# Context attention by batch behind the recurrence's loop, and a shorter front of grouped attention

## The diff under test

Three things are changed. First, the two standalone norms and the context attention block are replaced by a class `cross_attention`, whose steps take one batch each and stand in the recurrence's own block, behind (and at three places inside) its loop; the order in each engine's queue is fixed by hand. The constants are cast at the head of the recurrence's VectorE queue. Second, in grouped attention the classes' ends are read straight from PSUM, copied to 128 columns, turned by two TensorE transposes and reduced by VectorE, in place of a copy, and GpSimd's reduction over partitions; the division of the registers' softmax goes from GpSimd to ScalarE, ahead of the pipeline. Third, the class rows go from SBUF straight into the stacks (8 loads a quad in place of 4 from DRAM), and the parts of batches 1 to 3 are written between the maxima loads in place of all ahead of them.

```diff
@@ recurrence: TensorE, in and behind the loop
+                    if n == CONTEXT_KEYS_AT:
+                        cross.keys(pe)
+                    if n in CROSS_CENTER_AT:
+                        cross.center(pe, CROSS_CENTER_AT[n])
+                cross.mean(pe, 0)
                 center(B - 1)
+                cross.mean(pe, 1)
+                cross.center(pe, 2)
                 mean(B - 1)
+                cross.queries(pe, 0)
+                cross.queries(pe, 1)
+                cross.mean(pe, 2)
+                cross.scores(pe, 0)
+                cross.scores(pe, 1)
                 output(B - 1)
+                cross.queries(pe, 2)
+                cross.turn(pe, 0)
+                cross.center(pe, 3)
+                cross.scores(pe, 2)
+                cross.mean(pe, 3)
+                cross.attend(pe, 0)
+                cross.turn(pe, 1)
+                cross.turn(pe, 2)
+                cross.next_center(pe, 0)
+                cross.queries(pe, 3)
+                cross.attend(pe, 1)
+                cross.scores(pe, 3)
+                cross.next_mean(pe, 0)
+                cross.next_center(pe, 1)
+                cross.attend(pe, 2)
+                cross.turn(pe, 3)
+                cross.next_mean(pe, 1)
+                cross.attend(pe, 3)
+                cross.next_center(pe, 2)
+                cross.next_center(pe, 3)
+                cross.next_mean(pe, 2)
+                cross.next_mean(pe, 3)
@@ recurrence: ScalarE, behind the loop; root is Ln and Exp
+                    square_centered(b)
+                    inverse_root(b)
+                cross.copy_keys(act)
+                cross.square(act, 0)
+                cross.square(act, 1)
+                cross.root(act, 0)
+                square_centered(B - 1)
+                cross.root(act, 1)
+                cross.square(act, 2)
+                inverse_root(B - 1)
+                cross.copy_queries(act, 0)
+                cross.copy_queries(act, 1)
+                cross.root(act, 2)
+                cross.exp(act, 0)
+                cross.copy_queries(act, 2)
+                cross.copy_turned(act, 0)
+                cross.exp(act, 1)
+                cross.square(act, 3)
+                cross.exp(act, 2)
+                cross.root(act, 3)
+                cross.copy_turned(act, 1)
+                cross.copy_turned(act, 2)
+                cross.next_square(act, 0)
+                cross.copy_queries(act, 3)
+                cross.exp(act, 3)
+                cross.next_root(act, 0)
+                cross.next_square(act, 1)
+                cross.copy_turned(act, 3)
+                cross.next_root(act, 1)
+                cross.next_square(act, 2)
+                cross.next_square(act, 3)
+                cross.next_root(act, 2)
+                cross.next_root(act, 3)
@@ recurrence: VectorE
                         add(B - 1)
                     if n in TAKE_AT:
                         take(TAKE_AT[n])
+                cross.scale(dve, 0)
+                cross.scale(dve, 1)
                 gate(B - 1)
+                cross.lower(dve, 0)
+                cross.scale(dve, 2)
+                cross.weigh(dve, 0)
                 take(B - 1)
...
+                cross.lower(dve, 1)
+                cross.weigh(dve, 1)
+                cross.lower(dve, 2)
+                cross.weigh(dve, 2)
+                cross.add(dve, 0)
+                cross.scale(dve, 3)
+                cross.add(dve, 1)
+                cross.lower(dve, 3)
+                cross.weigh(dve, 3)
+                cross.next_scale(dve, 0)
+                cross.add(dve, 2)
+                cross.add(dve, 3)
+                cross.next_scale(dve, 1)
+                cross.next_scale(dve, 2)
+                cross.next_scale(dve, 3)
@@ context attention: one batch a step (new class, cut)
+class cross_attention:
...
+    def center(self, pe, b):
+        if b < 2:
+            pe.wait_ge(self.scanned, self.scans)
+        pe.wait_ge(self.added_x, b + 1)
+        if b == 2:
+            pe.wait_ge(self.added_heads, B)
+        self.nc.tensor.matmul(self.even(b), self.g.c("center"), self.x(b), start=True, stop=True)\
+            .then_inc(self.centered, 1)
...
+    def turn(self, pe, b):
+        pe.wait_ge(self.weighed, b + 1)
+        for t in range(QT):
+            last = self.nc.tensor.transpose(self.odd(b)[0:LC, bass.ts(t, 128)], self.p[:, QT * b + t, :],
+                                            self.g.c("ident"))
+        last.then_inc(self.turned, 1)
+    def attend(self, pe, b):
+        pe.wait_ge(self.pt_ready, b + 1)
+        self.nc.tensor.matmul(self.even(b), self.g.ctx[:, b, :], self.pt[:, b, :], start=True, stop=True)\
+            .then_inc(self.attended, 1)
+    def next_center(self, pe, b):
+        pe.wait_ge(self.added, b + 1)
+        self.nc.tensor.matmul(self.odd(b), self.g.c("center"), self.x(b), start=True, stop=True)\
+            .then_inc(self.n_centered, 1)
...
+    def add(self, dve, b):
+        dve.wait_ge(self.attended, b + 1)
+        self.nc.vector.tensor_tensor(self.x(b), self.even(b), self.x(b), ALU.add).then_inc(self.added, 1)
...
@@ attention_stage: SyncE
-            LOADS = 4 + (4 if classes else 0)
+            LOADS = 4 + (8 if classes else 0)
...
-                                sp.dma_start(stack[64 * par + TERM_ROWS:64 * par + KS, at, :, :],
-                                             classes[2 * s:2 * s + 2, b, :].unsqueeze(1).broadcast_to([2, 2, T]))\
-                                    .then_inc(stack_loaded[at], 16)
+                                for pr in range(2):
+                                    sp.dma_start(stack[64 * par + TERM_ROWS:64 * par + KS, at, pr, :],
+                                                 front.class_rows(b, s)).then_inc(stack_loaded[at], 16)
...
                     load_stack(0)
                     if front:
-                        front.store_classes(sp)
+                        sp.wait_ge(front.rows_made, 6)
+                        load_classes(0)
                     write_quad(2)
                     load_stack(1)
                     if front:
-                        front.wait_stored(sp)
-                        load_classes(0)
                         load_classes(1)
                     write_quad(3)
                     for u in range(2, NBUF):
                         load_stack(u)
                         if classes:
                             load_classes(u)
-                    for b in range(1, B):
-                        write_parts(b)
                     for u in range(1, QUADS):
+                        if u < B:
+                            write_parts(u)
                         load_maxima(u)
                         if u + NBUF - 1 < QUADS:
                             load_stack(u + NBUF - 1)
@@ grouped_front
             last.then_inc(self.v_made, 1)
+            if b == 1:
+                pe.wait_ge(self.widened, 1)
+                for n in range(2):
+                    last = nc.tensor.transpose(g.ps[:, 1, bass.ts(n, 128)], self.ends_wide[:, n, :], g.c("ident"))
+                last.then_inc(self.ends_turned, 1)
         pe.wait_ge(self.ones_set, 1)
         pe.wait_ge(self.rows_made, 6)
         for b in range(B):
...
                                  scale=self.SCALE, accum_out=self.total[:, b:b + 1]).then_inc(self.exped, 1)
+        for b in range(B):
+            act.wait_ge(self.inverted, b + 1)
+            nc.scalar.activation(self.p[:, b, :], self.p[:, b, :], ACT.Identity, scale=self.total[:, b:b + 1])\
+                .then_inc(self.averaged, 1)
     def registers_act(self, act, step):
...
         divide(3)
+        copy_key(2)
+        copy_key(3)
         dve.wait_ge(self.compared, 1)
         sim, rows, span, ends_all = self.sim, self.rows, self.span, self.ends_all
-        nc.vector.tensor_copy(sim[:, :], g.ps[:, 0, :]).then_inc(self.ended, 1)
-        dve.wait_ge(self.ended, 1)
-        nc.vector.tensor_reduce(self.ends[:, 0:1], sim[:, REG:T], AX.X, ALU.min, negate=True).then_inc(self.ended, 1)
-        nc.vector.tensor_reduce(self.ends[:, 1:2], sim[:, REG:T], AX.X, ALU.max).then_inc(self.ended, 1)
-        copy_key(2)
+        nc.vector.tensor_reduce(self.ends[:, 0:1], g.ps[:, 0, REG:T], AX.X, ALU.min, negate=True)\
+            .then_inc(self.ended, 1)
+        nc.vector.tensor_reduce(self.ends[:, 1:2], g.ps[:, 0, REG:T], AX.X, ALU.max).then_inc(self.ended, 1)
+        dve.wait_ge(self.ended, 2)
+        nc.vector.tensor_copy(self.ends_wide[:, :, :], self.ends[:, :].unsqueeze(2).broadcast_to([128, 2, 128]))\
+            .then_inc(self.widened, 1)
+        dve.wait_ge(self.ends_turned, 1)
+        nc.vector.tensor_reduce(ends_all[:, :], g.ps[:, 1, 0:256].rearrange("p (n k) -> p n k", n=2), AX.X, ALU.max)\
+            .then_inc(self.gathered, 1)
         dve.wait_ge(self.gathered, 1)
         nc.vector.tensor_tensor(span[:, :], ends_all[:, 0:1], ends_all[:, 1:2], ALU.add).then_inc(self.step, 1)
```

(189 more changed lines are left out.)

29 lines of the change are left out of this document (13 added, 16 removed).

## The computation

```python
x = x + rwkv6(layernorm(x))                      # recurrence: per-head norm, gate, output matmul W_o
q = layernorm(x) @ Wq.T + bq                     # context attention, 32 context rows a batch
k = ctx @ Wk.T + bk
x = x + softmax(q @ k.T / 32) @ ctx
x = x + ffn(layernorm(x))                        # dense attention, FFN and experts
...                                              # relative attention, latent attention
q, k, v = layernorm(x) @ W_qkv                   # grouped attention, 16 heads of 8
sim = (qg_n * q_n).sum(-1).mean(-1)              # per token, over the 507 tokens that are no registers
sim = (sim - sim.min()) / (sim.max() - sim.min())    # min and max over the tokens of all four batches
pos = sim > 0.9                                  # a token's class; it attends to its own class alone
x = x + attention_by_class(q, k, v, pos) @ W_proj + b_proj
```

## Where the time went without the edit

| | before |
|---|---|
| median of 3 runs | 1265.61 us (1259.9 to 1265.61) |
| profiled execution | 1263.1 us, span 1261.4 us |
| PE busy | 1117.4 us (89%) |
| DVE busy | 804.6 us (64%) |
| ACT busy | 741.0 us (59%) |
| POOL busy | 346.0 us (27%) |

### Its profile

How to read it: one execution, slowest core, us unless ns; L and a number is a source line. 1 busy time by engine, 2 the same in 40 slices (tenths; PEclk the granted TensorE clock), 3 DMA queues, 4 the chain that set the end, 5 groups by cost and what they waited for, 6 DMA issues and landing times. The chain is left out here.

```text
span 1261.4 us, 35646 instructions
## 1 busy us (share of the span) xinstructions
PE 1117.4 (89%) x14748; PEld 568.3 (45%) x14748; DVE 804.6 (64%) x1296; ACT 741.0 (59%) x1459; POOL 346.0 (27%) x673
## 2 busy tenths in 40 slices
PE   6997779888889999689999999999978786899996
PEld 2442344333324443256766766766745333222221
DVE  4894246877753333147777776776735555999985
ACT  5312363777744444356676776766745372799994
POOL 0552021333325433134323233332304333100000
PEclk9998676999999999799999999999999996899999
DMA  4000016111014330160021021010010004311100
GB/s 192 1 0 1 0 46 219 41 47 47 16 36 101 72 62 1 53 117 8 8 15 13 8 18 10 8 12 7 8 10 1 1 11 137 127 47 42 41 16 34
DMA packets 134479, 51.61 MB, mean 41 GB/s; under 512 B 103904, under 2 KB 126448, under 8 KB 133680
## 3 DMA queue, kind: packets, MB, share of 16 engines
q1 hardware_dynamic: 134284, 49.32, 16.5%
q10 hardware_dynamic: 36, 0.02, 0.0%
HBM read 33.12 MB, written 15.81 MB: 39 GB/s over the span
## 5 line engine op out<-in xcount | busy, mean ns | idle before, releaser
L2230 DVE TENSOR_REDUCE re_nmax<-ps 128x1 f32<-128x512 f32 x256 | 158.9, 683 | 88.3 <-PE ps L1998 88.3
L2141 ACT ACTIVATE normed<-ps,re_nmax 128x512 f32<-128x512 f32 x256 | 158.8, 688 | 89.6 <-DVE re_nmax L2230 89.6
L2019 PE MATMUL ps<-const,normed 128*128 128x128 f32 x1024 | 145.1, 281 | 7.8 <-ACT normed L2141 5.0
L1049 DVE TENSOR_REDUCE ga_nmax<-ps 128x2 f32<-128x1024 f32 x128 | 147.1, 1216 | 6.8 <-PE ps L805 6.8
L953 ACT ACTIVATE ga_pt<-ps 128x512 f32<-128x512 f32 x256 | 139.2, 598 | 16.3 <-PE ps L841 15.4
L2019 PEld LDWEIGHTS ps<-const,normed 128*128 128x128 f32 x1024 | 108.8, 141 | 36.3 <-ACT normed L2141 24.7
L1049 DVE TENSOR_REDUCE da_nmax<-ps 128x2 f32<-128x256 f32 (+3 forms) x128 | 101.9, 819 | 33.4 <-PE ps L816 32.5
L953 ACT ACTIVATE da_pt<-ps 128x512 f32<-128x512 f32 (+3 forms) x256 | 96.9, 436 | 44.0 <-PE ps L841 41.8
L1479 DVE TENSOR_TENSOR ex_u<-ps,ex_s 128x512 f32<-128x512 f32 x48 | 32.8, 690 | 98.7 <-PE ps L1344 75.8
L2147 ACT ACTIVATE re_pT<-ps 128x512 f32<-128x512 f32 x128 | 76.3, 597 | 28.4 <-PE ps L2019 20.6
L2250 DVE COPY re_pT<-ps 128x512 f32<-128x512 f32 x128 | 82.2, 684 | 10.8 <-PE ps L2019 10.1
(11 more groups left out here) (395 smaller groups left out, 2007.3 us busy)
## 6 DMA issues: line engine op xcount, KB each, us to landing
ex_gates<-gates_scratch SPq DMA_DIRECT2D x4, 2048.0 KB, 14.6
da_qst<-da_stacks SPq DMA_DIRECT2D x32, 96.0 KB, 2.2
da_kst<-da_stacks SPq DMA_DIRECT2D x32, 96.0 KB, 2.3
ga_qst<-ga_stacks SPq DMA_DIRECT2D x32, 96.0 KB
ga_kst<-ga_stacks SPq DMA_DIRECT2D x32, 96.0 KB
da_stacks<-da_qkparts SPq DMA_DIRECT2D x6, 384.0 KB, 3.3
ga_stacks<-ga_qkparts SPq DMA_DIRECT2D x6, 384.0 KB, 2.9
weights<-in_weights SPq DMA_DIRECT2D x1, 2048.0 KB, 7.5
```

What stands on the lines that cost most here:

```text
L1049: nc.vector.tensor_reduce(nmax[:, u % 2, :, pr, qt], g.ps[:, 2 * (step % S_GROUPS):2 * (step % S_GROUPS) + 2, 0:keys_of(qt)], AX.X, ALU.ma ...
L2019: last = nc.tensor.transpose(g.ps[:, bank_of("tile", s, idx), bass.ts(kt, 128)], p[:, QUAD_ORDER[idx], bass.ts(kt, 128)], g.c("ident"))
L2141: nc.scalar.activation(p[:, QUAD_ORDER[idx], :], g.ps[:, S_BANK + QUAD_ORDER[idx], :], ACT.Exp, bias=nmax[:, s % 2, idx:idx + 1]).then_inc ...
L2230: nc.vector.tensor_reduce(nmax[:, s % 2, idx:idx + 1], g.ps[:, S_BANK + quad, :], AX.X, ALU.max, negate=True).then_inc(maxed, 1)
```

## Forecast, written ahead of the run

TensorE was taken to bound the fused stretch, 34 us at full clock plus some 7 us of waits. From 1265.6 us, 28 for that stretch and 8 for grouped attention came off: 1229.6, predicted 1229.5 us, range 1218 to 1246.

## Measured

Run time went down by 2.5%.

The changed kernel takes 1233.03 us (median of 4 runs, 1232.45 to 1235.94) against 1265.44 us (4 runs, 1259.9 to 1265.61) for the kernel before: ratio 0.9753, 95% interval 0.9719 to 0.9786. The profiled execution has a span of 1230.7 us, before 1261.4 us.

What follows compares the result with a forecast made beforehand.

Steps and rivals of the forecast that it cites:

- Fused stretch: Between the recurrence's last scan and the next block: overlapping batches' steps cuts 69 us to 41, a gain of 28.
- The term for the waits: Between last scan and next block: batch 3's norm start and Ln, Exp and scaling after the last matmul leave some 7 us.
- the assumption of full speed: Between last scan and next block: TensorE's busy times, scaled by granted clock, total 34 us at full clock.
- the prediction's worst case: Between last scan and next block: clock stays at 0.63, TensorE needs 54 us, total gain falls to some 16 us.
- Earlier start of the scores: Front of grouped attention: transposes give the ends about 4 us earlier, direct loads skip DRAM; 7 us saved together.
- The doubled class loads are small and lie under: Grouped attention's pipeline: the doubled class loads are small and hidden under it; no time was added for them.
- the steady pipeline keeps its rate: Grouped attention's pipeline: its rate stays the same, so no gain or loss was counted.
- the spread of the writes and the registers' division: Grouped attention: spreading the parts' writes and dividing on ScalarE give back or add perhaps 1 us more.
- The slower outcome: Fused stretch gains nothing and grouped attention's maxima come late, ending at 1277 us; chance of slower 0.03.
- Queue orders that make TensorE wait for later batches: Fused stretch: hand-fixed orders make TensorE wait behind later batches' steps again and again, so the stretch gains nothing.
- The other half: Grouped attention: eight class loads and the parts' writes delay each quad's maxima by about 0.7 us in sixteen quads.

## Afterwards

### Why the prediction was right in the total and wrong in one step

The predicted time was 1229.5 us (range 1218 to 1246); measured 1233.03 us. That the two lie within 4 us is in part luck, as the errors of the steps below have opposite signs.

**Fused stretch: right, a little too small.** The step said that TensorE's work, 34 us at full clock, bounds the stretch, and that 7 us of waits stay, so 69 us become 41, a gain of 28. In the trace TensorE is busy 33.4 us and 3.6 us of waits stay: 37.0 us, a gain of 32.3. The term for the waits was mis-sized, 7 for 3.6. The recurrence's tail of batch 3 no longer stands alone, as other batches' norms and queries lie in its gaps. **This stretch is the main cause of the measured gain**: the kernel with this part alone, grouped attention put back as it was, took 1232.35 us against 1261.74 us for the kernel before on the same chip, a ratio of 0.9763 where the whole change has 0.9753.

**The clock: the assumption of full speed held in this stretch, and it was itself a result of the change.** Before, the granted clock was 0.72 in the mean of the stretch, with TensorE busy for 48.0 of 69.3 us; after, it was 0.99, with TensorE busy for 33.4 of 37.0 us. 0.5 is the level of 1.2 GHz, 1.0 that of 2.4 GHz. The Trainium skill, in "TensorE: Matmul & The Clock Gate", section "What's actually happening", says that the clock is set by how busy the array has been recently; the traces of this case agree. With the same steps in one block but one step at a time over all batches the stretch took 52.2 us at clocks of 0.74 to 0.88, with TensorE busy for 41.4 us. So the prediction's worst case, a clock that stays low, belonged to a kernel that still leaves TensorE waiting.

**Earlier start of the scores: right in kind, 6.0 us for 7.** The step said that turning the ends by TensorE and loading the class rows directly would save 7 us. The ends reach the next step 1.4 us after their reduction, before 5.2 us, and the pipeline's first exponential comes 6.0 us earlier, counted from the front's first copy of q (54.0 us, before 60.0). In this trace the rest is held back by the class loads: SyncE needs 5.0 us to issue the first eight, and TensorE, done with the registers' matmuls 7.9 us earlier than before, waits 3.0 us for the last of them where it waited 1.1. But the size isn't sure to a microsecond. With the parts written ahead of all maxima loads the same distance was 52.5 us, with the fused stretch step by step 52.3 us, both with this front and its eight loads, so 7.5 and 7.7 us saved. And with four class loads the first scores came no earlier (31.4 us after that copy, with eight 31.3), because TensorE had a lower clock for the registers' matmuls ahead of them, 0.78 where the changed kernel's trace shows 1.00.

**"The doubled class loads are small and lie under" the pipeline: this step failed.** They are small in bytes, but not in SyncE's queue. One issue from SBUF takes 0.56 to 0.58 us where one from the DRAM copy took 0.26, and there are eight for a quad of heads instead of four, so a quad's class rows hold the queue for about 4.9 us instead of 1.2 us. At the third quad the row maxima, which its second pass of scores needs, were ready at 1062.23 us but their load was issued at 1066.19 us, behind class loads and parts' writes, and TensorE's weight load waited 4.2 us. The pipeline took 170.1 us instead of 165.8. With four class loads from SBUF instead of eight the stall was 0.3 us and the pipeline took 164.7 us; with eight, and the parts written ahead of all maxima loads as before the change, the stall was 7.6 us. So the longer time of the class loads in the queue is the cause, from twice the loads and twice the time of each, and the new place of the writes makes it milder: with eight loads, moving the writes back cost 4.8 us of pipeline. Whether eight loads at the short issue time would stall wasn't run. Nothing in the prediction gave the queue a term: it took "the steady pipeline keeps its rate", and put the spread of the writes and the registers' division at 1 us. Grouped attention as a whole gained 6.0 and gave back 4.3 us in the traces, where 8 were forecast, and that net 1.7 us is too little for the timed runs to show.

**What hid it.** The fused stretch gave 4 us more than forecast and grouped attention 6 less. Another 4.2 us stand in the trace of after in a part of the program that the change doesn't touch. They aren't put down to the change: two kernels that are the same up to grouped attention took 846.9 and 846.1 us there, less than the 847.4 us before, and the changed kernel 851.6.

**The slower outcome**, forecast at 1277 us, had two halves. Queue orders that make TensorE wait for later batches didn't come: 3.6 us of idle time in 37. The other half, class loads and parts' writes that delay the maxima by about 0.7 us in each of sixteen quads, named the mechanism that the forecast itself had put at nothing. It came, but not in all sixteen quads: one wait of 4.2 us at the third, and, with the same grouped attention behind the stretch that goes step by step, waits of 1.7, 2.4 and 0.8 us at the second to fourth. Those are the quads whose maxima loads have parts' writes ahead of them.

### What to carry to other kernels

Where several short blocks stand one behind the other and each step waits for all batches, add TensorE's busy time at full clock over the blocks: one block with per-batch waits and an interleave of batches can come within a few microseconds of that sum, and the higher clock is part of the gain. Count a DMA by its issue time in its queue as well as by its bytes: small loads, times what one issue takes from that source, delay a load on the critical path that stands behind them in the queue. Read the waits of the queue itself: here its slack ahead of the maxima fell from 71.8 to 25.5 us, which the engines' busy times don't tell.

### What the runs showed of the hardware that was not expected

A transfer of class rows from one SBUF partition held SyncE's queue for 0.50 to 0.58 us (medians of 32 or more issues): 0.56 to 0.58 us with 2 rows of 512 bf16 elements, and 0.50 to 0.55 us with one row written four times. The four stores of the rows from SBUF to DRAM in the kernel before took as long, 0.58 us. The loads of the same rows from DRAM took 0.26 us an issue. Why the source matters wasn't tried.

Between the next block's start and the front of grouped attention the program is the same in all kernels, and yet that stretch took 847.4 us before, 851.6 after, 852.8 with the fused stretch alone, 846.9 with four class loads, 846.1 with the parts written first and 848.4 step by step:

```profile
139.40:991.00 851.60, 781.69 (x12649) 444.59 (x12650) 507.44 (x909) 503.72 (x1027) 280.62 (x604) 0.96 0.18 37
```

```profile
140.60:986.70 846.10, 774.25 (x12648) 440.17 (x12649) 507.36 (x908) 503.46 (x1027) 280.58 (x604) 0.97 0.18 37
```

In these two, of the changed kernel and of the one with the parts written first, VectorE, ScalarE and GpSimd are busy for the same time within 0.3 us; only TensorE differs, by 7.4 us in the busy time of the same instructions, with the granted clock at 0.96 or 0.97. Executions of one kernel differ by as much or more (with the fused stretch alone the four runs took 1227.0 to 1236.8 us), and a difference of that size in one trace is no evidence for a change.

GpSimd's reduction over partitions is a span of 0.37 us in the trace before, but it starts 4.8 us after its input is ready (1038.47 to 1043.30), with GpSimd shown idle ahead of it, and the step behind it waited 4.6 us (waiter, releaser: us in total, times, longest):

```profile
DVE gr_span L2575 <- POOL gr_ends_all L2637: 4.6, 1, 4.6
```

From the input to the next step it was 5.2 us; the widening copy, the two transposes and the reduction on TensorE and VectorE did the same in 1.4 us.
